# Normalised attention's preparation: chunks unrolled, projections two chunks ahead, one gelu for all tokens

### What is the reference?

```python
def proj(W, b):
    return (x @ W.T + b).reshape(B, T, H, dk).transpose(0, 2, 1, 3)
Q = proj(Wq, bq); K = proj(Wk, bk); V = proj(Wv, bv)
Qn = Q / jnp.maximum(jnp.linalg.norm(Q, axis=-1, keepdims=True), EPS)
Kn = K / jnp.maximum(jnp.linalg.norm(K, axis=-1, keepdims=True), EPS)
scores = jnp.einsum('bhqd,bhkd->bhqk', Qn, Kn) / jnp.sqrt(jnp.float32(dk))
attn = jax.nn.softmax(scores, axis=-1)
head_outs = jnp.einsum('bhqk,bhkd->bhqd', attn, V)
gate_static = jax.nn.sigmoid(g)[None, :, None, None]
h = jax.nn.gelu(x @ Wg1.T + bg1, approximate=False)
gate_logits = (h @ Wg2.T + bg2).mean(axis=1)
gate_dynamic = jax.nn.sigmoid(gate_logits)[:, :, None, None]
head_outs = head_outs * (gate_static * gate_dynamic)
```

### What does the change do?

The loops over chunks are written out. The new functions use two buffers in turn for heads (`qk_of`), stacks (`phi_stacks`) and transposed rows (`phi_xnT`). TensorE projects chunk c+2 ahead of the transposes of chunk c, the query, key and value products first and the gate's product behind them. VectorE takes chunk c+1 ahead of chunk c's stack and sums its squares between the two halves of that stack; ScalarE does the squares. The gate's product is copied to `gate_z`, and one gelu over all 2048 tokens, in ScalarE's order ahead of the group copies of chunk 2, gives the sum.

```diff
+        gate_z = big_words(120, T)[0:HID, :]
 # TensorE
-            def project(c):
+            def cos_qkv(c):
                 transposed(2, c)
-                pe.matmul(ps[7][0:HID, :], b_wg1[:, :], xnT[:, :], start=True, stop=True).then_inc(gate_psum, 1)
-                project_qkv(b_wqkv)
+                if c > 0:
+                    pe.wait_ge(qkv_taken, NC + c)
+                for t in range(TPC):
+                    for j in range(3):
+                        mm = pe.matmul(ps[2 + j][:, t * P:(t + 1) * P], phi_xnT[c % 2][:, t * P:(t + 1) * P],
+                                       b_wqkv[:, j * D:(j + 1) * D], start=True, stop=True)
+                mm.then_inc(qkv_psum, 1)
+                if c > 0:
+                    pe.wait_ge(gate_taken, c)
+                pe.matmul(ps[7][0:HID, :], b_wg1[:, :], phi_xnT[c % 2], start=True, stop=True).then_inc(gate_psum, 1)
+
+            def cos_transposes(c):
+                pe.wait_ge(stack_ready, c + 1)
+                for g in range(HG):
+                    if g == 2 and c + 3 < NC:
+                        front(2, c + 3)
+                    if c > 0 or g >= 2:
+                        pe.wait_ge(kq_ready, c * HG + g - 1)
...
             front(2, 0)
-            project(0)
+            cos_qkv(0)
             front(2, 1)
-            with pe.Fori(0, NC - 1) as c:
-                project(c + 1)
-                transpose_cos(0, c)
-                front(2, c + 2)
-            transpose_cos(0, NC - 1)
-            front_left(2)
+            cos_qkv(1)
+            front(2, 2)
+            for c in range(NC):
+                if c + 2 < NC:
+                    cos_qkv(c + 2)
+                cos_transposes(c)
 # ScalarE
-            front(2, 0)
-            gates(0)
-            front(2, 1)
+            cos_front(0)
+            cos_front(1)
+            gate_copy(0)
+            cos_square(0)
             root(NC)
-            with act.Fori(0, NC - 1) as c:
-                gates(c + 1)
-                take_cos(0, c)
-                front(2, c + 2)
-                root(c + (NC + 1))
-            take_cos(0, NC - 1)
+            gate_copy(1)
+            cos_front(2)
+            for c in range(NC):
+                if c + 1 < NC:
+                    cos_square(c + 1)
+                    root(NC + c + 1)
+                if c + 2 < NC:
+                    gate_copy(c + 2)
+                if c + 2 == NC:
+                    act.wait_ge(gate_taken, NC)
+                    act.activation(gate_z, gate_z, ACT.Gelu, bias=b_bg1[:, 0:1], accum_out=gsum[:, 0:1]).then_inc(gate_taken, 1)
+                for g in range(HG):
+                    act.wait_ge(stackT_psum, c * HG + g + 1 + HG)
+                    act.activation(KQ[:, g, :, c * CT:(c + 1) * CT],
+                                   ps[5 + g % 2].bitcast(F16).rearrange("p (a t) -> p a t", a=2), ACT.Copy).then_inc(kq_ready, 1)
+                    if g == 1 and c + 3 < NC:
+                        cos_front(c + 3)
 # VectorE (cos_take, cos_sums, cos_inverse, cos_scaled have the operations of lin_take, lin_sums, lin_inverse, lin_scaled)
             front(2, 0)
-            normed(0)
-            with dve.Fori(0, NC - 1) as c:
-                steps.enter(c, 10)
-                stacked(c)
-                normed(c + 1)
-            steps.leave(NC - 1)
-            stacked(NC - 1)
-            front_left(2)
+            front(2, 1)
+            cos_take(0)
+            cos_sums(0)
+            front(2, 2)
+            cos_inverse(0)
+            cos_scaled(0)
+            for c in range(NC):
+                more = c + 1 < NC
+                if more:
+                    cos_take(c + 1)
+                cos_stack(c, 0)
+                if more:
+                    cos_sums(c + 1)
+                cos_stack(c, 1)
+                dve.wait_ge(qkv_taken, NC + c + 1)
+                dve.tensor_copy(scrap[:, :], ones[:, 0:1]).then_inc(v_ready, 1)
+                if more:
+                    cos_inverse(c + 1)
+                if c + 3 < NC:
+                    front(2, c + 3)
+                if more:
+                    cos_scaled(c + 1)
...
-            dve.wait_ge(gate_taken, NC)
-            steps.done(dve.tensor_reduce(gmean[:, :], gsum[:, :], AX, ALU.add))
-            dve.tensor_scalar(gmean[:, :], gmean[:, :], 1.0 / T, None, ALU.mult).then_inc(gmean_ready, 1)
+            dve.wait_ge(gate_taken, NC + 1)
+            dve.tensor_scalar(gmean[:, :], gsum[:, 0:1], 1.0 / T, None, ALU.mult).then_inc(gmean_ready, 1)
```

More of the change, by code:

```diff
@@ L681, in project_qkv @@
                 mm.then_inc(qkv_psum, 1)
[L683 to L695, removed]
             def cos_tile(m):
@@ L892, in _ @@
             pe.wait_ge(wb_in, WB_IN)
-            def project(c):
+            def cos_qkv(c):
                 transposed(2, c)
-                pe.matmul(ps[7][0:HID, :], b_wg1[:, :], xnT[:, :], start=True, stop=True).then_inc(gate_psum, 1)
-                project_qkv(b_wqkv)
+                if c > 0:
[15 more added lines that the diff above has]
+                        pe.wait_ge(kq_ready, c * HG + g - 1)
+                    for a, stack in enumerate(phi_stacks[c % 2]):
+                        for t in range(TPC):
+                            mm = pe.transpose(ps[5 + g % 2].bitcast(F16)[:, a * CT + t * P:a * CT + (t + 1) * P],
+                                              stack[:, t * H + g * HG:t * H + (g + 1) * HG, :].rearrange("p h w -> p (h w)"),
+                                              ident16[:, :])
+                    mm.then_inc(stackT_psum, 1)
             front(2, 0)
-            project(0)
+            cos_qkv(0)
             front(2, 1)
-            with pe.Fori(0, NC - 1) as c:
-                project(c + 1)
-                transpose_cos(0, c)
-                front(2, c + 2)
-            transpose_cos(0, NC - 1)
-            front_left(2)
+            cos_qkv(1)
[4 more added lines that the diff above has]
+                cos_transposes(c)
+            pe.sem_inc(xT_psum, 1)
+            pe.wait_ge(kq_ready, NC * HG)
             pe.wait_ge(gmean_ready, 1)
@@ L1295, in _ @@
             proto_layer(1, 0)
[L1297 to L1301, removed]
             def cos_attend():
@@ L1313, in _, with gate_copy, cos_front, cos_square @@
             stats(2)
-            def gates(c):
+            def gate_copy(c):
                 act.wait_ge(gate_psum, c + 1)
-                act.activation(cz[0:HID, 0, :], ps[7][0:HID, :], ACT.Gelu, bias=b_bg1[:, 0:1],
-                               accum_out=gsum[:, bass.ds(c, 1)]).then_inc(gate_taken, 1)
-            front(2, 0)
-            gates(0)
-            front(2, 1)
-            root(NC)
-            with act.Fori(0, NC - 1) as c:
-                gates(c + 1)
-                take_cos(0, c)
-                front(2, c + 2)
-                root(c + (NC + 1))
-            take_cos(0, NC - 1)
+                act.activation(gate_z[:, c * CT:(c + 1) * CT], ps[7][0:HID, :], ACT.Copy).then_inc(gate_taken, 1)
+            def cos_front(c):
+                act.wait_ge(xT_psum, NFR * 2 + c + 1)
+                act.activation(phi_xnT[c % 2], ps[0][:, :], ACT.Copy).then_inc(xT_ready, 1)
+            def cos_square(c):
+                act.wait_ge(qk_biased, NC + c + 1)
+                act.activation(qk_sq, qk_of[c % 2], ACT.Square).then_inc(qk_squared, 1)
+            cos_front(0)
+            cos_front(1)
+            gate_copy(0)
+            cos_square(0)
+            root(NC)
+            gate_copy(1)
[15 more added lines that the diff above has]
+                        cos_front(c + 3)
+            act.sem_inc(xT_ready, 1)
             act.wait_ge(glogit_psum, 1)
@@ L1521, in _ @@
             dve.wait_ge(wa_in, WA_IN)
[L1523 to L1556, removed]
             def lin_take(c):
@@ L1786, in _, with cos_take @@
-            normed(0)
-            with dve.Fori(0, NC - 1) as c:
-                steps.enter(c, 10)
-                stacked(c)
-                normed(c + 1)
-            steps.leave(NC - 1)
-            stacked(NC - 1)
-            front_left(2)
-            dve.wait_ge(gate_taken, NC)
-            steps.done(dve.tensor_reduce(gmean[:, :], gsum[:, :], AX, ALU.add))
-            dve.tensor_scalar(gmean[:, :], gmean[:, :], 1.0 / T, None, ALU.mult).then_inc(gmean_ready, 1)
+            def cos_take(c):
+                dve.wait_ge(qkv_psum, NC + c + 1)
+                steps.mark(dve.tensor_tensor(b4(qk_of[c % 2][:, 0, :]), b4(ps[2]), rep(b_bqkv[:, 0:D], TPC), ALU.add))
+                dve.tensor_tensor(b4(qk_of[c % 2][:, 1, :]), b4(ps[3]), rep(b_bqkv[:, D:2 * D], TPC), ALU.add).then_inc(qk_biased, 1)
+                dve.tensor_tensor(vaug[:, c * TPC:(c + 1) * TPC, :, 0:DH], ps[4].rearrange("p (t h d) -> p t h d", t=TPC, h=H),
+                                  rep(b_bqkv[:, 2 * D:3 * D], TPC).rearrange("p t (h d) -> p t h d", h=H), ALU.add).then_inc(qkv_taken, 1)
@@ new lines, in cos_sums, with cos_inverse, cos_scaled @@
```

(27 more changed lines are left out.)

### What does the profiler show before the change?

The page is one execution under the profiler, slowest core; times in us unless marked ns, Lnnn a source line. Parts: engine busy times, 40 slices in busy tenths (PEclk is TensorE's granted clock), DMA queues, the critical chain, the costliest instruction groups (busy, mean ns, idle before and its releaser), DMA issues. The chain is left out here.

```text
span 2106.1 us, 32620 instructions
## 1 busy us (share of the span) xinstructions
PE 1745.9 (83%) x12806; PEld 737.7 (35%) x12806; DVE 1301.5 (62%) x2300; ACT 1373.1 (65%) x1841; POOL 67.6 (3%) x146
## 2 busy tenths in 40 slices
PE   5858588888888877793796769999999999997388
PEld 4536421111111156563465412222222222223256
DVE  5586700000000086676887789999999898972687
ACT  1113599999999933322574717777777777776266
POOL 2000000000000000110002400000000000000000
PEclk9879889999999988895898979999999999998599
DMA  1000000000000000001000000000000000000000
GB/s 53 1 15 1 0 1 1 1 1 1 1 1 1 1 5 1 1 2 40 1 0 6 1 0 1 1 1 1 1 1 1 1 1 1 1 1 24 17 1 21
DMA packets 10527, 11.14 MB, mean 5 GB/s; under 512 B 1984, under 2 KB 8480, under 8 KB 10400
## 3 DMA queue, kind: packets, MB, share of 16 engines
q1 hardware_dynamic: 10400, 9.36, 1.5%
HBM read 8.25 MB, written 1.05 MB: 4 GB/s over the span
## 5 line engine op out<-in xcount | busy, mean ns | idle before, releaser
L1434 ACT ACTIVATE probs<-banks 128x512 f32<-128x512 f32 x1024 | 529.3, 603 | 187.0 <-PE banks L1166 185.6
L2094 DVE TENSOR_REDUCE W4K<-banks 128x2 f32<-128x1024 f32 x472 | 556.2, 1221 | 65.0 <-PE banks L1176 65.0
L1309 ACT ACTIVATE BIG<-banks 128x1536 f32<-128x1536 f32 x342 | 459.4, 1585 | 2.8 <-PE banks L707 2.6
L1166 PE MATMUL banks<-BIG 128*128 128x512 f16 x1024 | 308.8, 385 | 4.0 <-DVE W4K L2116 2.8
L719 PE MATMUL banks<-BIG 128*32 128x512 f32 x2048 | 275.9, 611 | 6.0 <-DVE W4K L1753 5.6
L1188 PE MATMUL banks<-probs,W4K 128*32 128x512 f32 x2048 | 273.6, 606 | 0.8 <-ACT probs L1434 0.6
L707 PE MATMUL banks<-BIG 32*128 32x512 f16 x1024 | 134.9, 389 | 61.1 <-ACT BIG L1309 60.9
L1166 PEld LDWEIGHTS banks<-BIG 128*128 128x128 f16 x1024 | 81.4, 97 | 290.6 <-ACT probs L1434 249.0
L1753 DVE COPY W4K<-banks 128x512 f32<-128x512 f32 x16 | 11.1, 692 | 268.0 <-PE banks L719 268.0
L1176 PE MATMUL banks<-BIG 64*128 64x512 f16 x944 | 146.7, 385 | 0.6
L1387 ACT ACTIVATE W4K<-banks 128x1024 f32<-128x1024 f32 x64 | 65.4, 1022 | 100.0 <-PE banks L1042 93.1
(11 more groups left out here) (349 smaller groups left out, 1994.5 us busy)
## 6 DMA issues: line engine op xcount, KB each, us to landing
BIG<-in_m_w SPq DMA_DIRECT2D x2, 1024.0 KB, 5.6
BIG<-W4K SPq DMA_DIRECT2D x64, 1.0 KB
out<-X SPq DMA_DIRECT2D x1, 1024.0 KB, 5.1
a_proj<-in_a_proj SPq DMA_DIRECT2D x16, 1.0 KB
BIG<-in_f_B SPq DMA_DIRECT2D x1, 256.0 KB, 2.8
BIG<-in_f_A SPq DMA_DIRECT2D x1, 256.0 KB, 3.1
a_proj<-in_r_wr SPq DMA_DIRECT2D x1, 256.0 KB, 2.7
W4K<-in_r_br SPq DMA_DIRECT2D x1, 256.0 KB, 3.3
```

The costliest lines, as they stand in the source:

```text
L1166: pe.matmul(ps[score_bank(m)], RK[:, head, kt * P:(kt + 1) * P], RQ[:, head, i % NC * CT:(i % NC + 1) * CT], start=True, stop=True).then_i ...
L1309: act.activation(cprobs[:, m % CRING:m % CRING + w, :], banks[:, m % (2 * CW):m % (2 * CW) + w, :], ACT.Exp, scale=1.0 / (S_COS * S_COS * ...
L1434: act.activation(probs[:, kt % 2, j, :], ps[score_bank(m)], ACT.Exp, scale=1.0 / (S_ROT * S_ROT * (DH + RD) ** 0.5)).then_inc(rexp_done, 1)
L2094: dve.tensor_reduce(mxp[:, b % 2, col0:col0 + TPC * NC + 1:TPC * NC], banks[:, bank:bank + 2, :], AX, ALU.max).then_inc(ring_taken, 1)
```

### How fast was the old version?

| | before |
|---|---|
| median of 3 runs | 2102.18 us |
| profiled execution, its time and its span | 2108.18 us, 2106.1 us |
| mean granted TensorE clock | 0.923 |
| busy share of the span: PE, DVE, ACT | 83%, 62%, 65% |
| 218 to 232 us: busy of 14 us, PE, DVE, ACT; clock | 9.41, 11.30, 8.89; 0.85 |
| 232 to 245 us: busy of 13 us, PE, DVE, ACT; clock | 7.34, 10.53, 7.41; 0.87 |
| 258 to 272.2 us: busy of 14.2 us, PE, DVE, ACT; clock | 5.34, 5.68, 7.32; 0.56 |
| 300 to 360 us: busy of 60 us, PE, DVE, ACT; clock | 51.39, 2.48, 60.00; 1.00 |
| table loads of ScalarE for L1244 (root) and L1316 (gelu) in the stage | 4 and 4, 1283 ns each |

### Faster or slower?

The kernel now needs 0.6% less time.

The changed kernel takes 2090.47 us, the median of 4 runs (2089.6 to 2090.85), against 2102.72 us (4 runs) of the kernel before beside it: a ratio of 0.994, 95% interval 0.9923 to 0.9957, 12.25 us less.

A forecast was written before the change was run, and what follows sets the result against it. No engine was always busy in the stage; VectorE's chain of work and waits bounded it. Three periods save 11 us, the last 1 more, the prologue under 1, less 1 charged: first exponential 12 us earlier, 2090 us, range 2085 to 2096.

The forecast's parts named there:

- That the stage's saving comes off the end: Attention behind the stage: ScalarE is full from the first exponential, so the stage's saving shortens the kernel nearly one for one.
- The period: VectorE's time between starts of two stacks: 13.3 to about 9.6 us, 11 us over three periods, last 1 us more.
- The square, counted as 1.22 us a chunk: VectorE's chunk: the square's 1.22 us leaves it, since ScalarE does it in 1.06 us.
- charged 1 us for this and for the long gelu: Loss of 1 us: long gelu ahead of chunk 2's copies, and TensorE's transposes held behind projection and gate at lower clock.
- The table loads, counted as gone from every chunk's path: ScalarE: with one gelu each chunk's loads go, and VectorE's 1.75 us wait for the root, whose load takes 1.28 us.
- The long gelu, counted with 2.3 us and its load of 1.28 us: ScalarE, ahead of chunk 2's copies: the one gelu takes an estimated 2.3 us, its table load 1.28 us.
- The other side: Rival: in-order queues lock engines, period stays 13.3 us, gelu adds 3.6 us: 2106 us; chances 0.06 within 0.2%, 0.02 slower.

### Why was the prediction right?

The prediction was 2090 us, within 2085 to 2096 us, and the kernel takes 2090.47 us. That the time falls, and by how much, was right; that it was met to half a microsecond is luck, since several terms were off and made up for each other, and stages that no edit touched move by more than that.

**Main cause.** The stage of the normalised attention's preparation was a chain of VectorE with waits in it, and it became 13.86 us shorter (68.14 to 54.28 us), all of it between the start of the first stack and the end of the last (42.88 to 28.90 us). There VectorE's work fell from 34.29 to 26.09 us and its idle time from 8.59 to 2.81 us. The work that left is the squares and what was moved to an earlier time or dropped; the idle time that left is that for the root, 5.7 us. Work and waits went together with the order: with VectorE's new order but projections one chunk ahead the stage was 65.20 us and the time 2100.95 us, since VectorE then waited 2.65, 5.08 and 5.22 us for projections. Squares put back on VectorE alone returned 1.1 us, and a gelu for each chunk put back alone returned nothing in the length of the stage (53.98 us) and an estimated 1.3 us at the same speed of TensorE. Without the new orders the work that left does count: with one gelu for all tokens put alone into the kernel before, the stage was 63.72 us; with everything of the change except the orders of VectorE and of TensorE's projections it was 60.19 us; both orders together brought the last 5.9 us. The shares therefore don't add. What the new orders bring with the squares and the gelu left as they were before was not run.

**That the stage's saving comes off the end.** Right. The attention's exponentials behind the stage take as long as before (461.4 and 461.3 us from the start of the first to that of the last), and between the two profiled executions all that lies behind the stage differs by 0.6 us. The stage's 13.86 us and the 12.25 us of the timed medians are 1.6 us apart; the stages that no edit touched differ by more than that from execution to execution, so these 1.6 us are not assigned to a cause.

**The period.** From the start of one chunk's stack to that of the next, the forecast was a fall from 13.3 to about 9.6 us, and 1 us more in the last; measured are 9.3, 10.4 and 6.5 us, 13.98 us in the middle against 12. The term missing from the sum was VectorE's take of the second chunk (its bias additions, which read the projections): 1.8 us of it (216.81 to 218.62 us) moved ahead of the first stack, where it fitted without making that part longer (18.47 and 18.27 us).

**The square, counted as 1.22 us a chunk.** Oversized. With the squares put back on VectorE the stage was 55.40 us, 1.1 us longer and not 4 x 1.22 us, because VectorE had waited 1.82 and 2.15 us for ScalarE's squares. The wait of 2.15 us arose when TensorE, at its lower level of 1.2 GHz (a granted clock of 0.5), took 5.46 us for the projection of the third chunk, where it was 2.94 us for the second and the fourth; that held back the transposes, the copies and the square behind the copies. TensorE after, in the projections of the second and the third chunk (window, length, busy time, granted clock):

```profile
210.68:213.60 2.92, 2.92 (x25) 1.00 0.00 0
218.84:224.30 5.46, 5.46 (x25) 0.50 0.00 0
```

Ahead of the slow one TensorE had stood idle for 3.63 us until VectorE's take of the second chunk was done. In the kernel with a gelu per chunk the same projection took 4.67 us and the wait was 1.16 us, so the wait follows the projection. The prediction had charged 1 us for this and for the long gelu; the wait alone was 2.15 us, so that term was undersized.

**The table loads, counted as gone from every chunk's path.** Right only for the old order, where one gelu in their place took 4.4 us off the stage. In the new order a gelu per chunk, with its eight loads of 1.28 us, gave a stage of 53.98 us. Some of these loads run while ScalarE waits for sums or for the gate's product anyway; the first delayed a square, and VectorE's wait for it was 3.43 us in place of 1.82 us; TensorE, which ran at its higher level for more of the first and the third projection (4.38 and 4.67 us at a granted clock of 0.65 and 0.61, in place of 5.03 and 5.46 us at 0.56 and 0.50), gave those 1.6 us back. The wait for the root did not come back in any chunk. It was taken away by VectorE's new order, in which half a stack of 1.4 us lies between the sums and the use of the root, and would have gone without the one gelu.

The Trainium skill, page "ScalarE: Activation LUTs", section "Table sets: the hidden batching unit", says that cheap functions such as copies stand in every table set, and that calls should be batched by set. The traces agree with the first as far as they go: copy, square and root follow each other without a load. For this kernel in its new order the batching showed nothing in the length of the stage (54.28 us with it, 53.98 us without); an estimate from the waits, at the same speed of TensorE, is 1.3 us.

**The long gelu, counted with 2.3 us and its load of 1.28 us.** Right that it would cost little. It took 2.00 us and its load 1.28 us. From the end of the last stack to the first exponential it is 7.11 us, and was 6.79 us.

**The other side.** The strongest way to no gain was seen in engines that lock one another: squares behind copies, and transposes behind projections at the lower clock, with the period left at 13.3 us. This lock did occur once, as the wait of 2.15 us, and not in every period. A neighbour of it is real: with the projection one chunk later in TensorE's order VectorE waits for projections, and the gain all but went (ratio to the kernel before 0.999, 0.998 to 0.9999).

### What carries over to other kernels?

When an engine's chain is full of small waits, first look what independent work of the next chunk can lie beside each wait, and check that its input is there by then: taking a chunk early without its projection made the stage 5.0 us longer than leaving it in series. Savings of single parts don't add: a gelu per chunk that cost 4.4 us with its table loads in one order cost an estimated 1.3 us in another, and a square of 1.22 us that is moved to another engine comes back as a wait for that engine. A gain of half a per cent in one stage is best read from that stage's start and end in the trace, since the stages around it move by several us.

### What did the runs show of the hardware that was not expected?

**Unchanged stages move by 3.8 us, along with TensorE's clock.** The stage began at 204.07 us before and at 200.35 us after, and in the six other kernels between 200.40 and 204.17 us, though no edit touched what is ahead of it. TensorE over the first 200 us (busy time and the granted clock), before and then after:

```profile
core 0: us, PE busy (x), PEclk, DMA share, GB/s
0.00:200.00 200.00, 144.51 (x755) 0.88 0.07 18
```

```profile
0.00:200.00 200.00, 141.49 (x758) 0.91 0.07 18
```

The mean granted clock was 0.91 in the two kernels whose stage began at 200.35 and 200.40 us, 0.89 and 0.88 in the two at 201.74 and 201.77 us, and 0.88 or 0.87 in the four at 203.86 to 204.17 us. A short stretch tells less: from 60 to 100 us the clock was 0.86 before and 0.94 after, but 0.97 in three of the late ones. When the level was 1.2 and when 2.4 GHz thus differed between executions of the same code; what decides it in a given one, and whether the clock alone moves the stage's start, is not shown by these runs. The Trainium skill, page "TensorE: Matmul & The Clock Gate", section "What's actually happening", notes that the number of matmuls at the lower level varies from run to run for the same kernel; the traces agree as far as the mean clock of the same code shows it (0.87 to 0.91).

**A table load is 1.28 us and can start ahead of the wait of its function.** In the kernel with a gelu per chunk a load began at 223.68 us, and the root that it was for at 225.78 us, when its sums came. At 213.50 us a load began 0.01 us after a copy's end, and the gelu at 214.80 us, 0.02 us after the load's. The Trainium skill, page "ScalarE: Activation LUTs", section "What ACT_TABLE_LOAD costs", gives about 1283 ns for the load, which the traces show, and about 1380 ns of drain beside it, 2.66 us for a switch. Of the drain these traces show nothing: from the copy's end to the gelu's start it is 1.31 us, and the measurement decides.
